# Splitting the output products of eight quads into three fp32r products in an eight-core Mamba-2 layer

**Profile.** The page is one execution under the profiler, slowest core; times in us unless marked ns, Lnnn a source line. Parts: engine busy times, 40 slices in busy tenths (PEclk is TensorE's granted clock), DMA queues, the critical chain, the costliest instruction groups (busy, mean ns, idle before and its releaser), DMA issues.

```text
span 239.7 us, 4080 instructions; the slowest of 8 cores (238.0 to 239.7 us)
## 1 busy us (share of the span) xinstructions
PE 225.0 (94%) x1498; PEld 186.0 (78%) x1498; DVE 143.6 (60%) x367; ACT 99.6 (42%) x195; POOL 80.0 (33%) x101
## 2 busy tenths in 40 slices
PE   0769998999999999999999999999999999999993
PEld 0569997897999788788896968978879696965440
DVE  2339988645977164537197653868489672736332
ACT  2333567253443254555940270323632643362320
POOL 7201400309356716230001046055725246172300
PEclk9979999999999999999999999999999999999999
DMA  2999889999999999795939548596969560403501
GB/s 82 264 308 332 271 227 340 347 317 345 340 332 324 340 358 350 264 338 187 355 126 316 212 161 324 175 320 226 357 238 334 213 246 3 175 23 152 180 8 46
DMA packets 11319, 59.05 MB, mean 246 GB/s; under 512 B 3000, under 2 KB 3512, under 8 KB 4508
## 3 DMA queue, kind: packets, MB, share of 16 engines
q1 hardware_dynamic: 11292, 58.72, 71.7%
HBM read 57.73 MB, written 0.66 MB: 244 GB/s over the span
## 4 chain that ended last, share of the span: by engine, by line
PE 87%; DVE 6%; DMA 5%; SPq 0%; ACT 0%; issue 0%
PE bank L172 29%; PE bank L1135 23%; PE bank L1011 23%; DMA w_raw<-in_w_bc 3%; DVE acc L194 3%; PE bank L1106 2%; PE bank L1192 1%; DMA zn<-in_x_win 1%; PE bank L1121 1%; PE bank L1039 1%; PE bank L1041 1%; PE bank L1099 1%; PE bank L1078 1%; PE bank L1057 1%; PE bank L1047 1%; PE bank L1087 0%
## 5 line engine op out<-in xcount | busy, mean ns | idle before, releaser
L194 DVE SCALAR_TENSOR_TENSOR acc<-bank,params,acc 128x128 f32<-128x128 f32 (+2 forms) x240 | 84.0, 357 | 45.8 <-ACT acc L182 40.1
L172 PE MATMUL bank<-xt,w_raw 128*128 128x131 f32 (+2 forms) x640 | 89.9, 287 | 3.2 <-DMA w_raw<-in_w_bc 2.0
L172 PEld LDWEIGHTS bank<-xt,w_raw 128*128 128x128 f32 x640 | 83.0, 193 | 10.6 <-issue 5.7
L182 ACT ACTIVATE acc<-bank,params 128x128 f32<-128x128 f32 (+2 forms) x80 | 37.0, 463 | 90.8 <-PE bank L172 90.2
L1011 PE MATMUL bank<-xt,g_raw 128*128 128x128 f32 x512 | 67.5, 275 | 0.0
L1011 PEld LDWEIGHTS bank<-xt,g_raw 128*128 128x128 f32 x512 | 62.6, 192 | 0.0
L1135 PE MATMUL bank<-o_raw,zn 128*128 128x512 f32 x128 | 58.1, 598 | 0.0
L547 POOL TENSOR_TENSOR z_t<-hs,sg 128x512 f32<-128x512 f32 x14 | 17.8, 1269 | 79.4 <-issue 45.1
L1135 PEld LDWEIGHTS bank<-o_raw,zn 128*128 128x128 f32 x128 | 23.2, 190 | 23.4 <-issue 23.4
L539 POOL TENSOR_TENSOR sg<-sg,coef 128x512 f32<-128x512 f32 x14 | 17.8, 1271 | 31.4 <-ACT sg L605 21.7
L904 DVE TENSOR_REDUCE s<-sq 128x128 f32<-128x512 f32 x16 | 16.7, 1047 | 5.7 <-POOL sq L557 5.5
(11 more groups left out here) (172 smaller groups left out, 148.6 us busy)
## 6 DMA issues: line engine op xcount, KB each, us to landing
g_raw<-in_w_gate SPq DMA_DIRECT2D x16, 1024.0 KB, 11.1
w_raw<-in_w_hs SPq DMA_DIRECT2D x16, 1024.0 KB, 9.1
o_raw<-in_w SPq DMA_DIRECT2D x16, 1024.0 KB, 8.3
w_raw<-in_w_bc SPq DMA_DIRECT2D x4, 1024.0 KB, 13.7
g_raw<-in_w_base SPq DMA_DIRECT2D x1, 1024.0 KB, 6.1
wra_s<-in_w_ra SPq DMA_DIRECT2D x1, 272.0 KB, 11.8
zn<-in_x_win SPq DMA_DIRECT2D x1, 256.0 KB, 3.1
zn<-in_w_dt SPq DMA_DIRECT2D x1, 256.0 KB, 3.1
```

The source lines that it names most:

```text
L172: mm = pe.matmul(to, s.w_raw[n % NW][:, k, jj * P:(jj + 1) * P], s.xt[:, k, WIN - width:WIN], start=(k == 0), stop=(k == KD - 1))
L182: act.activation(s.acc[:, t % NACC, columns(t)], slot(s, t)[:, KC - 1:KC - 1 + n], ACT.Identity, bias=s.taps[:, t, KC:NTAP], scale=s.taps[ ...
L194: dve.scalar_tensor_tensor(out=a, in0=slot(s, t)[:, k:k + n], scalar=s.taps[:, t, k:k + 1], in1=a, op0=ALU.mult, op1=ALU.add).then_inc(s.c ...
```

**Timings so far.**

| what | value |
|---|---|
| time, median of 3 | 245.43 us (243.31 to 266.41) |
| profiled execution's own time | 241.42 us |
| its span, slowest core | 239.7 us (the others from 238.0) |
| granted TensorE clock | 0.993 to 1.000 |
| PE busy | 225.0 us (94%) |
| VectorE, ScalarE, GpSimd busy | 143.6, 99.6, 80.0 us (60%, 42%, 33%) |
| the chain that ended last | PE 87%, DVE 6%, DMA 5% |
| silu of two tiles, ScalarE L210 | mean 419 ns (412 for 128x256) |
| silu of a gate, 128x512, ScalarE L605 | mean 597 ns |
| squares, GpSimd L557 | mean 1039 ns |
| sum of squares, VectorE L904 | mean 1047 ns |

**Reference program.**

```python
def mamba2(x, in_proj_w, conv_w, conv_b, dt_bias, A_log, D, norm_weight, out_proj_w):
    proj = x @ in_proj_w.T                       # x is (1, 1024, 512), layer-normed
    gate, hBC, dt = split(proj, [8192, 8192 + 8192 + 2048])
    hBC = silu(causal_conv4(hBC, conv_w) + conv_b)
    hs, B, C = split(hBC)                        # 128 heads of 64; 8 groups of B and C, 128 states
    dt = softplus(dt + dt_bias)
    y = chunked_scan(hs, B, C, dt, -exp(A_log))  # chunks of 128 tokens
    y = y + D * hs
    xg = y * silu(gate)
    xr = xg per group of 1024 channels
    xr = xr * rsqrt(mean(xr * xr) + 1e-5)
    return (xr * norm_weight) @ out_proj_w.T     # 8192 -> 512

g = silu(xn @ W_base.T + b_base + lora_of_the_top_2_of_8_experts(xn))
out = x + mamba2(xn, ...) * g                    # xn = layernorm(x)
```

**Modification.** In quads 7 to 14 the output product is made of three products of type fp32r, which keeps a 32-bit word but multiplies at a lower precision: high part of z by high part of the weights, high by rest, rest by high. ScalarE copies the weights of quad q-2 into fp32r in two halves during step q, before and after the second silu. VectorE subtracts the high part of the first half, at the end of its step. GpSimd subtracts the second half, ahead of its work for quad q, and splits z of each quad itself: a product into `z_raw`, a copy to fp32r, a subtraction. The new tiles lie over memory whose first use is over. The wide pair moves from quads 6 and 7 to 4 and 5. The diff, with repeated parts cut:

```diff
-WP = 3
+WP = 2
 W0, W1 = 2 * WP, 2 * WP + 1
+THREE = range(W1 + 2, NQ - 1)          # quads 7 to 14
+ZL = 3
...
+        def twice(first, second, shape):
+            with nc.sbuf_tensor(first, shape, F32) as early:
+                pass
+            return early, sb(second, shape, F32R)
...
-        o_raw = [sb(f"o_raw{i}", [P, QT, D], F32) for i in range(NO)]
+        o_raw, o_low = zip(*(twice(f"o_raw{i}", f"o_low{i}", [P, QT, D]) for i in range(NO)))
-        zn = sb("zn", [P, ZR, QT, CH], F32)
+        zn, z_high = twice("zn", "z_high", [P, ZR, QT, CH])
-        b_ch = sb("b_ch", [P, G, PAIR], F32)
+        b_ch, z_low = twice("b_ch", "z_low", [P, G, PAIR])
-        mix = sb("mix", [P, WBLK, BLOCK, CH], F32)
+        mix, w_high0 = twice("mix", "w_high0", [P, WBLK, BLOCK, CH])
-        tokens = sb("tokens", [P, 4, QW], F32)
+        tokens, w_high1 = twice("tokens", "w_high1", [P, 4, QW])
...
 GpSimd
+                def low_half(q):
+                    if q not in THREE:
+                        return
+                    i = q - THREE.start
+                    js = slice(QT // 2, QT)
+                    pool.wait_ge(high_done, 2 * i + 2)
+                    raw = o_raw[q % NO][:, js, :]
+                    pool.tensor_tensor(o_low[q % NO][:, js, :], raw, w_high[i % 2][:, js, :].bitcast(F32), ALU.subtract).then_inc(low_pool_done, 1)
+
                 for n, q in enumerate(ORDER):
+                    low_half(q - 2)
...
-                    pool.tensor_tensor(zn[:, q % ZR], zq, nw_t[:, q, :].unsqueeze(2).to_broadcast([P, QT, CH]),
-                                       ALU.mult).then_inc(zn_done, 1)
+                    if q in THREE:
+                        i = q - THREE.start
+                        raw, high = z_raw[:, i % 2], z_high[:, q % ZR]
+                        if i == 0:
+                            pool.wait_ge(ydiag_psum, 2)
+                        if i >= ZL:
+                            pool.wait_ge(out_psum, q - ZL + 1)
+                        pool.tensor_tensor(raw, zq, nw_t[:, q, :].unsqueeze(2).to_broadcast([P, QT, CH]), ALU.mult).then_inc(zraw_done, 1)
+                        pool.wait_ge(zraw_done, i + 1)
+                        pool.tensor_copy(high, raw).then_inc(zhigh_done, 1)
+                        pool.wait_ge(zhigh_done, i + 1)
+                        pool.tensor_tensor(z_low[:, i % ZL], raw, high.bitcast(F32), ALU.subtract).then_inc(zn_done, 1)
+                    else:
+                        (the multiplication into zn, as before)
                     if n >= 2:
                         pool.wait_ge(s2_done, n - 1)
                     pool.tensor_tensor(sq[:, n % 2], zq, zq, ALU.mult).then_inc(sq_done, 1)
+                low_half(NQ - 2)
...
 ScalarE
+                def high_half(q, n):
+                    if q not in THREE:
+                        return
+                    i = q - THREE.start
+                    if n == 0:
+                        act.wait_ge(o_in[q % NO], 16 * (q // NO + 1))
+                        if i >= 2:
+                            act.wait_ge(out_psum, q - 1)
+                        else:
+                            act.wait_ge(ydiag_psum, 2)
+                            act.wait_ge(y_turned, 2)
+                    js = slice(n * QT // 2, (n + 1) * QT // 2)
+                    act.activation(w_high[i % 2][:, js, :], o_raw[q % NO][:, js, :], ACT.Copy).then_inc(high_done, 1)
...
+                    high_half(q - 2, 0)
                     if live(q):
                         hs_two(q, 2)
+                    high_half(q - 2, 1)
...
 VectorE
+                def low_half(q):
+                    if q not in THREE:
+                        return
+                    i = q - THREE.start
+                    js = slice(0, QT // 2)
+                    dve.wait_ge(high_done, 2 * i + 1)
+                    raw = o_raw[q % NO][:, js, :]
+                    dve.tensor_tensor(o_low[q % NO][:, js, :], raw, w_high[i % 2][:, js, :].bitcast(F32), ALU.subtract).then_inc(low_done, 1)
...
                     (after the taps of a quad and the products of the wide pair)
+                    low_half(q - 2)
...
 TensorE, in output(q)
+                    if q in THREE:
+                        i = q - THREE.start
+                        pe.wait_ge(low_done, i + 1)
+                        pe.wait_ge(low_pool_done, i + 1)
+                        for jj in range(QT):
+                            high, w = z_high[:, q % ZR, jj, :], w_high[i % 2][:, jj, :]
+                            pe.matmul(to[:], high, w, start=(q % 2 == 0 and jj == 0), stop=False)
+                            pe.matmul(to[:], high, o_low[q % NO][:, jj, :], start=False, stop=False)
+                            mm = pe.matmul(to[:], z_low[:, i % ZL, jj, :], w, start=False, stop=(q % 2 == 1 and jj == QT - 1))
+                    else:
+                        (one f32 matmul for each jj, as before)
```

More of the change, by code:

```diff
@@ L9 @@
 F32 = mybir.dt.float32
+F32R = mybir.dt.float32r
 BF16 = mybir.dt.bfloat16
@@ L251, in cores_program @@
         exp_r = sb("exp_r", [ROWS, WBLK, BLOCK, CH], BF16)
-        mix = sb("mix", [P, WBLK, BLOCK, CH], F32)
+        mix, w_high0 = twice("mix", "w_high0", [P, WBLK, BLOCK, CH])
         w_prev = sb("w_prev", [REACH, PAIR_HEADS], F32)
-        tokens = sb("tokens", [P, 4, QW], F32)
+        tokens, w_high1 = twice("tokens", "w_high1", [P, 4, QW])
+        w_high = (w_high0.rearrange("p a h l -> p a (h l)"), w_high1)
+        z_low = z_low.rearrange("p g t -> p (g t)")[:, 0:ZL * QW].rearrange("p (s j t) -> p s j t", s=ZL, j=QT)
+        z_raw = g_wide.rearrange("p (s j) t -> p s j t", s=2)
         x_prev, x_own, y_skip, y_off = (tokens[:, i, :] for i in range(4))
@@ L310, in cores_program @@
         gc_done, z_done, wz_done, sq_done, zn_done = sem("gc_done"), sem("z_done"), sem("wz_done"), sem("sq_done"), sem("zn_done")
+        low_pool_done = sem("low_pool_done")
+        high_done, low_done, zraw_done, zhigh_done = sem("high_done"), sem("low_done"), sem("zraw_done"), sem("zhigh_done")
         s2_done, ss_psum, out_psum = sem("s2_done"), sem("ss_psum"), sem("out_psum")
@@ L552, in _ @@
                         pool.wait_ge(tables_in, 16 * NTABLES)
-                    pool.tensor_tensor(zn[:, q % ZR], zq, nw_t[:, q, :].unsqueeze(2).to_broadcast([P, QT, CH]),
-                                       ALU.mult).then_inc(zn_done, 1)
+                    if q in THREE:
[11 more added lines that the diff above has]
+                    else:
+                        pool.tensor_tensor(zn[:, q % ZR], zq, nw_t[:, q, :].unsqueeze(2).to_broadcast([P, QT, CH]),
+                                           ALU.mult).then_inc(zn_done, 1)
                     if n >= 2:
@@ L1133, in output @@
                         pe.wait_ge(evac_done, m)
-                    for jj in range(QT):
-                        mm = pe.matmul(out_bank(m)[:], zn[:, q % ZR, jj, :], o_raw[q % NO][:, jj, :], start=(q % 2 == 0 and jj == 0),
-                                       stop=(q % 2 == 1 and jj == QT - 1))
+                    to = out_bank(m)
+                    if q in THREE:
[8 more added lines that the diff above has]
+                    else:
+                        for jj in range(QT):
+                            mm = pe.matmul(to[:], zn[:, q % ZR, jj, :], o_raw[q % NO][:, jj, :], start=(q % 2 == 0 and jj == 0),
+                                           stop=(q % 2 == 1 and jj == QT - 1))
                     mm.then_inc(out_psum, 1)
```

**Forecast.** TensorE bounded the kernel before at 10.9 us a step; the change closes a ring of 14.0 us a turn. About 244 us plus 22 (20 in six turns, 2 at the end) gives 266; predicted 265 us, range 253 to 273.

**Outcome.** Change in run time: +12.1%.

The changed kernel took 271.39 us (median, 269.77 to 273.46) where the kernel before took 242.74 us in the same comparison; the ratio is 1.121, 95% interval 1.113 to 1.128. Its profiled execution has a span of 270.1 us on the slowest core (265.7 on the quickest) where the kernel before had 239.7.

The account below looks back on a forecast made before the run.

Parts of the forecast that it names:

- a ring of waits: Across ScalarE, GpSimd and VectorE, quads 9 to 15: one turn of 14.0 us exceeds TensorE's 10.9 us step.
- TensorE's wait for free slots: On TensorE: its saving of about 0.8 us per quad is swallowed by these waits.
- The turn: One round from silu through GpSimd's work, sum and six taps to the next silu: 14.0 us, about 7 before.
- Six turns: Quads 9 to 15: six turns take 84 us where those steps took about 64, so +20 us.
- The end: Last taps to the end: GpSimd still owes the rests of quads 13 and 14, growth of about 2 us.
- TensorE's saving: Output groups: twelve fp32r products take 2.8 us instead of 3.6, about 0.8 us less per quad, 6.5 in eight.
- The pair's place: The wide pair's move, taken as neutral.
- The way to the other side: GpSimd's new operations nearly twice as fast, a turn fits TensorE's step: about 238.5 us; faster by over 2% given 0.06.

**Why the prediction was right.**

It forecast 265 us with a range of 253 to 273, slower, by a ring of waits; 271.39 us were measured, slower by 12.1%. The way and the mechanism came as forecast, the growth was forecast too small: 22 us added to 244, where 28.65 were measured over 242.74 (30.4 between the spans of the two profiles). Those 30.4 us are 3.6 ahead of step 9, 20.5 in the six turns and 6.3 at the end; the forecast had 0, 20 and 2. That 271.39 still lies in the range is owed to the range's width and to a base taken 1 us high.

**The main cause.** Of the 30.4 us, 20.5 come from one ring of waits whose turn is longer than TensorE's step. The change closes a ring over three engines: ScalarE's last silu of a quad, its high copy of the output weights behind it, GpSimd's subtraction of those weights, then on GpSimd the coefficient, z, its weighing, the copy, the rest and the squares, then VectorE's sum of squares, six taps, and with them the next silu. A turn takes 13.8 us in the trace; TensorE needed 10.9 us a step before and would need less now. With nothing but GpSimd's subtraction moved behind the squares, all work kept, cores that kept their clock took 245.3 to 247.3 us instead of 265.7 to 270.1. With VectorE's sum moved behind the taps instead, and GpSimd's order kept, they took 252.4 to 256.3. With only the 1.27 us coefficient product taken out of the ring, a turn fell to 12.47 us and the kernel to 262.05 us. TensorE's wait for free slots, which the forecast had swallow its saving, shows too: its projections waited 11.4 us for VectorE's taps, at most 1.2 before.

**The turn: forecast 14.0 us, measured 13.8, once 15.1.** Its terms came close: the weights' subtraction, priced as two products of half the size, 2.5 forecast and 2.35 measured, the high copy 1.0 and 1.05, the copy of z 0.5 and 0.61. The odd turn of 15.1 us is the step with the routing, which was not in the sum; of its 1.3 us more, 0.9 are GpSimd's copy of z, 1.49 us there (195.10 to 196.59) beside VectorE's subtraction (194.06 to 196.12).

**Six turns, +20 us: measured +20.5.** From the output group of step 9 to the last taps the slowest core of the profile takes 85.5 us (158.25 to 243.72) where the kernel before took 65.0 (154.64 to 219.62).

**The end: forecast +2 us, measured +6.3. This is a term that was mis-sized.** From the last taps to the end it is 26.4 us against 20.1. The forecast gave as its reason that GpSimd still owes the weights' rests of quads 13 and 14. In the trace quad 14's output group waits for VectorE's half of its subtraction instead, which stands behind the sum of squares and the sum of the gate's bias, and ends 1.1 us later (255.7 against 254.6). And it runs at half the clock after a wait of 4.8 us. The chain of waits shows both:

```profile
252.35 0.04 DVE s L969
252.39 0.92 issue
253.31 0.68 DVE ffn_gate L1031
253.99 1.73 DVE o_low L957
255.72 0.24 issue
255.96 0.77 PE bank L1207
256.73 0.43 PE bank L1208
257.16 0.43 PE bank L1209
```

0.43 us a product is nearly twice the 0.233 us at full clock. The granted clock (the last figure but two) is 0.50, the 1.2 GHz level:

```profile
255.00:261.00 6.00, 5.04 (x12) 4.05 (x13) 1.69 (x4) 2.44 (x3) 0.00 (x0) 0.50 0.03 8
```

Twelve products take 5.2 us from the first start to the next matmul (255.96 to 261.18) instead of 2.9, and the last f32 group, at a granted 0.81, 4.5 instead of 3.7. Together 1.1 + 2.3 + 0.8 = 4.2 us, about the miss of this term (6.3 - 2). The Trainium skill, "TensorE: Matmul & The Clock Gate", section "What's actually happening", has the array fall to half its clock after idleness and rise with activity; the trace agrees: TensorE waited 4.8 us and was granted 0.50 behind it, where it had 0.79 from 245 to 255 us.

**TensorE's saving: forecast 0.8 us a quad, measured 0.55.** Twelve products take 2.88 us, 0.24 each as forecast (twelve of them had been written down as 2.8); but the f32 group takes 3.43 us from its start to the start of the next matmul, not the 3.6 of the row's duration, which runs on past that start. It did not matter, since the ring bound the steps from 9 on.

**The pair's place: forecast neutral, and neutral.** The old kernel with only this change took 238.0 to 239.9 us on cores at full clock, 237.4 to 240.4 without it.

**Ahead of step 9: forecast nothing, measured 3.6 us.** The slowest core of the profile reached its output group of step 9 3.6 us later than before, the median core 1.8 us (155.3 against 153.4). Of this 1.4 us come from the change, the same on all eight cores: between the output groups of steps 7 and 8 it is 12.8 us, where the old kernel with only the pair moved has 11.4. GpSimd splits quad 7 ahead of its work for the pair's second quad, whose squares so come late, and TensorE waits for their sum ahead of step 8's output group:

```profile
147.34 0.38 PE L1187 MATMUL bank<-ones_at,s 128*128 128x1 f32 x2 [1.26 <-DVE s L969]
```

The other 2.2 us are that core's late start: 79.2 us at its first output group, where the other seven cores had 75.4 to 77.5 and the slowest core before 77.05. Why it starts late is not shown.

**The way to the other side** (GpSimd's new operations nearly twice as fast, 238.5 us) did not come: they ran at the rates of its old ones (2353 ns for 1024 elements with two inputs, 1269 for 512).

**What the ring does not explain.** With it cut by moving GpSimd's subtraction, the kernel still took about 8 us more than before on such cores (246.6 against 238.5), where the work says it should be a few less. On one core (245.3 against 238.1 us) this can be placed: 1.4 us in step 8, as above; 3.9 in the step with the routing chain, 14.8 us between two output groups where it was 10.9; 2.7 in the last step with projections, where TensorE waits 2.1 us for GpSimd's subtraction; the rest gives back 0.8. With VectorE's sum moved instead, the routing's step lasts 18.45 us beside steps of 10.6. That VectorE and GpSimd get in each other's way there is seen in the trace; that another place for the routing would cure it is not shown: moved to step 8 it held up a mean square that the next gate waits for, and cost 2% on a chip at low clock.

**What to carry to other kernels.**

When work is given to an engine with idle time, follow its program order all the way around: what it waits for, what stands behind it, and whether one of those feeds the engine that releases it in the next step. If that circle's sum is longer than the step of the engine that bounds the kernel, the circle is the new step, whatever the busy shares say (here 43%). The cure is order, not less work: put what is needed late (the weights' rest, two steps ahead of its use) behind what is needed soon (the squares), and price each term of a ring times the number of turns.

**What the runs showed of the hardware.**

- Some small VectorE operations, with two inputs in SBUF or with one, last until a GpSimd operation that is under way ends. In the changed kernel one with two inputs of 8 elements, 0.17 us elsewhere in the same chain, took 2.24 us and ended at 191.24 us, where GpSimd's 2.34 us subtraction ended at 191.22; a reduction and a reciprocal with one input took 0.16 us beside GpSimd's z:

```profile
188.88 2.34 POOL L553 TENSOR_TENSOR o_low<-o_raw,w_high 128x1024 fp32r<-128x1024 f32 x1 [4.68 <-ACT w_high L669]
189.00 2.24 DVE L756 SCALAR_TENSOR_TENSOR route_cnt<-route_cnt,route_eq 128x8 f32<-128x8 f32 x1
...
192.69 0.16 DVE L765 TENSOR_REDUCE m<-route_ex 128x1 f32<-128x8 f32 x1
```

With VectorE's sum moved, an operation with one tensor and a scalar from SBUF waited as well (2.01 us instead of 0.22). The Trainium skill, "GPSIMD Engine Reference", section "1. Specifications", says that GpSimd's SBUF interfaces are shared with VectorE, with contention for VectorE instructions that have two SBUF inputs or run in a 2-port perf mode; the trace agrees for the two inputs, and in which mode the operation with one tensor ran it does not show. It goes the other way too: with GpSimd's subtraction moved behind the squares, its z began 0.4 us into VectorE's 1024-element subtraction (204.00 and 203.60 us) and took 1.95 us instead of 1.27.

- An fp32r matmul with 512 columns is one instruction and takes 0.233 us from start to start at full clock, where each of the two instructions of an f32 matmul takes 0.43.
- The changed kernel was granted 0.915 to 0.936 of the clock on average where the one before had 0.993 and more, and with the ring cut cores came back to 0.98. On the slowest core it is granted 1.00 from 60 to 189 us. The low stretches are of two kinds. Where TensorE waited, the mean falls: 0.66 from 189 to 204 us, with TensorE busy for 8.0 of 15 us, and 0.50 from 255 to 261 us, after a wait of 4.8 us. But from 204 to 232 us it is 0.81 to 0.83 with TensorE busy all the time, and with only the coefficient taken out of the ring the like stretch (200 to 225 us) has 1.00; so that the ring brings the 0.81 is not shown. Neither lengthens a turn; at the end the 0.50 cost 2.3 us in twelve products, and the 0.81 cost 0.8 in the last f32 group.
